# Shared products from step 65 and a merged projection path for the last batch

## The diff under test

The jobs start at step 65, not 68. The last group of values is issued at step 64, ahead of the other pieces of step 65. Two scatters of batch 1 go from step 59 to 63, behind batch 2's inverse root; batch 2's gate, routing, ranking and scatters go to later steps. In the last batch both token tiles go together: the output transposes use banks A and BB (`yy_turn`), the normalised values are transposed into one bank (`nn_turn`), and one projection fills bank A (`pproj`). The loads of the second expert matrix are at other steps.

```diff
--- before.py
+++ after.py
@@ -71,12 +71,15 @@
            "n_turn1": 24, "proj1": 27, "stats": 28, "norm": 29, "h2_turn": 31, "gate": 33, "g_turn": 34, "route": 34, "tag": 35,
            "rank": 36, "send0": 38, "send1": 38, "send2": 41, "send3": 39}
 
-BACK_SECOND = {**BACK_AT, "rank": 40, "send0": 41, "send1": 42, "send2": 43, "send3": 43}
-BACK_THIRD = {**BACK_AT, "n_turn1": 26, "proj1": 28, "stats": 29, "norm": 30, "h2_turn": 33, "gate": 34, "g_turn": 35,
-              "route": 35, "tag": 36, "rank": 37, "send0": 39, "send1": 39, "send2": 41, "send3": 41}
-BACK_LAST = {"y_out0": 10, "y_out1": 18, "spread": 18, "y_turn0": 19, "n_turn0": 19, "y_turn1": 21, "proj0": 21,
-             "n_turn1": 21, "proj1": 22, "stats": 22, "norm": 23, "h2_turn": 24, "gate": 25, "g_turn": 26,
-             "route": 26, "tag": 27, "rank": 27, "send0": 27, "send1": 29, "send2": 28, "send3": 28}
+BACK_SECOND = {**BACK_AT, "rank": 40, "send0": 41, "send1": 42, "send2": 47, "send3": 47}
+BACK_THIRD = {**BACK_AT, "n_turn1": 26, "proj1": 28, "stats": 29, "norm": 30, "h2_turn": 34, "gate": 36, "g_turn": 37,
+              "route": 39, "tag": 39, "rank": 40, "send0": 40, "send1": 40, "send2": 41, "send3": 41}
+BACK_LAST = {"y_out0": 10, "y_out1": 17, "spread": 17, "yy_turn": 18, "nn_turn": 19, "pproj": 20,
+             "stats": 20, "norm": 21, "h2_turn": 22, "gate": 23, "g_turn": 24,
+             "route": 24, "tag": 25, "rank": 25, "send0": 25, "send1": 25, "send2": 25, "send3": 25}
+BACK_NAMES = ("y_out0", "y_out1", "spread", "y_turn0", "n_turn0", "y_turn1", "proj0", "n_turn1", "proj1", "yy_turn",
+              "nn_turn", "pproj", "stats", "norm", "h2_turn", "gate", "g_turn", "route", "rank", "tag", "send0", "send1",
+              "send2", "send3")
 FIRST = FRONT_FIRST["stats"]
 
 
@@ -86,7 +89,7 @@
 WARM_BLOCKS = 2
 WARM_AT = {("qkv0", 0): 6, ("qk_turn0", 0): 4, ("qk_turn1", 0): 4, ("qkv0", 1): 8, ("qk_turn0", 1): 4,
            ("qk_turn1", 1): 7}
-JOBS = STEPS * B + 4
+JOBS = STEPS * B + 1
 
 W13_COLS = KC * 2 * HIDDEN
 W13_EARLY = 5
@@ -121,7 +124,7 @@
 PADS = -(-XS_TILES // PAD)
 
 
-W2_AT = (1, 5, 8, 12)
+W2_AT = (1, 3, 9, 11)
 EARLY_CLEAR = 9
 CLEAR_AT = range(0, 2 * (PADS - EARLY_CLEAR), 2)
 
@@ -137,9 +140,9 @@
 
     for stage, tables in (("max", [MAXIMA_AT] * B), ("front", [FRONT_FIRST, FRONT_SECOND] + [FRONT_AT] * (B - 2)),
                           ("back", [BACK_AT, BACK_SECOND, BACK_THIRD, BACK_LAST])):
-        for name in tables[0]:
+        for name in (BACK_NAMES if stage == "back" else tables[0]):
             for b in range(B):
-                if step == STEPS * b + tables[b][name]:
+                if name in tables[b] and step == STEPS * b + tables[b][name]:
                     yield stage, name, b
     for n in range(len(PARTS_W)):
         if part_at(n) == step:
@@ -158,9 +161,9 @@
 
 
 T_TURN = turns("h_turn", "qk_turn0", "qk_turn1", "m_turn0", "m_turn1", "y_turn0", "y_turn1", "n_turn0", "n_turn1",
-               "h2_turn", "g_turn", "rank")
-A_TURN = turns("qkv0", "qkv1", "proj0", "proj1")
-B_TURN = turns("qkv0", "qkv1", "gate")
+               "h2_turn", "g_turn", "rank", "nn_turn")
+A_TURN = turns("qkv0", "qkv1", "proj0", "proj1", "yy_turn", "pproj")
+B_TURN = turns("qkv0", "qkv1", "gate", "yy_turn")
 
 
 def program(nc, x, c_t, wmod, wqkv, wproj, gate, w13, w2, ident, mask, rope, ltri, iota, dest, out):
@@ -225,7 +228,7 @@
         PR = sb("PR", [P, PSLOTS, 3 * P])
         mod4 = PR[0:B, :, :].rearrange("p n q -> p (n q)")[:, 0:4 * C]
         ysb = sb("ysb", [P, 4, T])
-        rden = sb("rden", [P, HEADS])
+        rden = sb("rden", [P, TILES, HEADS])
         yn = sb("yn", [P, C])
         g8 = sb("g8", [EXPERTS, C])
         y_p = two("y", [P, KC, P])
@@ -273,6 +276,8 @@
 
         shared_y = xn[:, 0, :, :]
         hf = rb[:, :]
+        yn_last = [yn, xn[:, 1, 0, :]]
+        y_last = [w[:, 0:KC * T] for w in qk_p]
         padrow = gb_bc[:, :, :].rearrange("p b n -> p (b n)")[:, 0:ROW]
         raw = rows[:, :, :].rearrange("p i n -> p (i n)")
         wqkv_raw = raw[:, 0:KC * 3 * C]
@@ -646,6 +651,10 @@
                             act.wait_ge(S["a_full"], A_TURN["back", f"proj{(i - 1) % 2}", (i - 1) // 2] + 1)
                         nc.scalar.copy(y_p[0][:, :, :], TB[:, 0:C].rearrange("p (k q) -> p k q", k=KC))\
                           .then_inc(S["y_hi"], 1)
+                    if name == "nn_turn":
+                        for c in range(2):
+                            act.wait_ge(stack_sem[(B - 1) % 2][c], 16 * 6 * ((B - 1) // 2 + 1))
+                        nc.scalar.copy(y_last[0], TB[:, :]).then_inc(S["y_hi"], 1)
                     if name == "h2_turn":
                         nc.scalar.copy(h2(0, b), TB[:, :].rearrange("p (k q) -> p k q", k=KC)).then_inc(S["h2_hi"], 1)
                     if name == "gate":
@@ -938,11 +947,11 @@
                         i = TILES * b + int(name[-1])
                         dve.wait_ge(S["t_full"], T_TURN[key] + 1)
                         yv = TB[:, :].rearrange("p (h w) -> p h w", h=HEADS)
-                        link(VE.reciprocal(rden[:, :], yv[:, :, D]))
+                        link(VE.reciprocal(rden[:, 0, :], yv[:, :, D]))
                         if i:
                             dve.wait_ge(S["t_full"], T_TURN["back", f"n_turn{(i - 1) % 2}", (i - 1) // 2] + 1)
                         VE.tensor_tensor(yn[:, :].rearrange("p (h d) -> p h d", h=HEADS), yv[:, :, 0:D],
-                                         rden[:, :].unsqueeze(2).to_broadcast([P, HEADS, D]), ALU.mult)\
+                                         rden[:, 0, :].unsqueeze(2).to_broadcast([P, HEADS, D]), ALU.mult)\
                           .then_inc(S["t_free"], 1)
                     if name in ("n_turn0", "n_turn1"):
                         dve.wait_ge(S["y_hi"], TILES * b + int(name[-1]) + 1)
@@ -960,6 +969,30 @@
                         VE.tensor_tensor(delta[:, :], A[:, 0:C], spread[:, 2, :], ALU.mult).then_inc(S["a_free"], 1)
                         dve.wait_ge(S["a_free"], A_TURN[key] + 1)
                         VE.tensor_tensor(x_sb[:, i, :], x_sb[:, i, :], delta[:, :], ALU.add).then_inc(S["x1_ready"], 1)
+                    if name == "yy_turn":
+                        dve.wait_ge(S["t_full"], T_TURN["back", "n_turn1", B - 2] + 1)
+                        dve.wait_ge(S["rows_ready"], B - 1)
+                        for t, (bk, full, free, turn) in enumerate(((A, "a_full", "a_free", A_TURN),
+                                                                    (BB, "b_full", "b_free", B_TURN))):
+                            dve.wait_ge(S[full], turn[key] + 1)
+                            yv = bk[:, :].rearrange("p (h w) -> p h w", h=HEADS)
+                            link(VE.reciprocal(rden[:, t, :], yv[:, :, D]))
+                            VE.tensor_tensor(yn_last[t][:, :].rearrange("p (h d) -> p h d", h=HEADS), yv[:, :, 0:D],
+                                             rden[:, t, :].unsqueeze(2).to_broadcast([P, HEADS, D]), ALU.mult)\
+                              .then_inc(S[free], 1)
+                    if name == "nn_turn":
+                        dve.wait_ge(S["y_hi"], TILES * b + 1)
+                        low(y_last[1], TB[:, :], y_last[0]).then_inc(S["t_free"], 1)
+                    if name == "pproj":
+                        dve.wait_ge(S["a_full"], A_TURN[key] + 1)
+                        dve.wait_ge(S["spread_ready"], 16 * (b + 1))
+                        dve.wait_ge(S["x1_ready"], TILES * b)
+                        mine, step_x = x_sb[:, TILES * b:TILES * (b + 1), :], xn[:, 1, :, :]
+                        VE.tensor_tensor(step_x, A[:, :].rearrange("p (t n) -> p t n", t=TILES),
+                                         spread[:, 2, :].unsqueeze(1).to_broadcast([P, TILES, C]), ALU.mult)\
+                          .then_inc(S["a_free"], 1)
+                        dve.wait_ge(S["a_free"], A_TURN[key] + 1)
+                        VE.tensor_tensor(mine, mine, step_x, ALU.add).then_inc(S["x1_ready"], TILES)
                     if (stage, name) == ("back", "stats"):
                         dve.wait_ge(S["x1_ready"], TILES * (b + 1))
                         stats(1, b)
@@ -1164,6 +1197,25 @@
                     for g in range(4):
                         last = TR(TB[:, g * P:(g + 1) * P], ysb[:, g, t * P:(t + 1) * P], ident_f[:, :])
                     last.then_inc(S["t_full"], 1)
+                if name == "yy_turn":
+                    pe.wait_ge(S["y_out"], 2 * b + 2)
+                    for t, (bk, full) in enumerate(((A, "a_full"), (BB, "b_full"))):
+                        for g in range(4):
+                            last = TR(bk[:, g * P:(g + 1) * P], ysb[:, g, t * P:(t + 1) * P], ident_f[:, :])
+                        last.then_inc(S[full], 1)
+                if name == "nn_turn":
+                    pe.wait_ge(S["a_free"], A_TURN["back", "yy_turn", b] + 1)
```

(16 more changed lines are left out.)

## The computation

```python
mod = (silu(c) @ wmod)                       # sa, ca, ga, sb, cb, gb per batch
h = layernorm(x) * (1 + ca) + sa
x = x + ga * attention(h)                    # causal, RoPE, 16 heads, then @ w_proj.T
h = layernorm(x) * (1 + cb) + sb
probs = softmax(h @ gate_w.T); top 2 of 8 experts
y = sum over the top 2: prob * (silu(h @ w1.T) * (h @ w3.T)) @ w2.T
y = y + (silu(h @ sw1.T) * (h @ sw3.T)) @ sw2.T        # the shared expert, every token
return x + gb * y
```

## Where the time went without the edit

| what | value |
|---|---|
| median of 3 runs | 283.07 us (281.38 to 283.71) |
| profiled execution's own time | 281.1 us |
| its span in the trace | 279.3 us |
| PE busy | 220.4 us (79%), mean granted clock 0.918 |
| DVE busy | 195.2 us (70%) |
| ACT busy | 123.4 us (44%) |
| POOL busy | 74.0 us (27%) |

### Profiler output for the unedited kernel

How to read it: one execution, slowest core, us unless ns; L and a number is a source line. 1 busy time by engine, 2 the same in 40 slices (tenths; PEclk the granted TensorE clock), 3 DMA queues, 4 the chain that set the end, 5 groups by cost and what they waited for, 6 DMA issues and landing times.

```text
span 279.3 us, 5530 instructions
## 1 busy us (share of the span) xinstructions
PE 220.4 (79%) x1709; PEld 181.8 (65%) x1709; DVE 195.2 (70%) x566; ACT 123.4 (44%) x288; POOL 74.0 (27%) x90
## 2 busy tenths in 40 slices
PE   4988875959977997779779467987799999999600
PEld 1562454837855795567647336976799999999500
DVE  6664876775857889767785657777768776775266
ACT  4335622432653364536466435256235555565200
POOL 6021020011101111050100700282622444444472
PEclk9599999797999999999988975699999999999955
DMA  6999823773496004720803650210233343421093
GB/s 206 356 340 322 221 89 104 236 246 132 152 243 173 0 5 121 205 70 21 238 0 109 181 154 8 52 57 21 77 95 99 95 133 104 132 68 31 5 327 119
DMA packets 29973, 37.33 MB, mean 134 GB/s; under 512 B 4068, under 2 KB 24805, under 8 KB 29946
## 3 DMA queue, kind: packets, MB, share of 16 engines
q1 hardware_dynamic: 24234, 28.89, 35.5%
q0 software_dynamic: 1872, 4.23, 4.3%
q10 hardware_dynamic: 3840, 3.86, 4.2%
HBM read 16.60 MB, written 14.86 MB: 113 GB/s over the span
## 4 chain that ended last, share of the span: by engine, by line
PE 50%; DVE 23%; DMA 8%; issue 6%; POOL 5%; SPq 4%; ACT 4%; POOLq 0%; DVEq 0%; ACTq 0%
PE ST L1072 12%; PE A L1072 6%; PE Y L1072 5%; DVE rowmax L874 3%; PE Y L1125 3%; PE TB L1072 3%; SPq L434 3%; PE SQ L1250 3%; PE SQ L1111 2%; DMA arena_hi<-m_lo 2%; PE BB L1072 2%; DMA ysb<-in_wmod 2%; PE ST L1092 2%; POOL rstd L512 2%; DMA rows<-ys 2%
## 5 line engine op out<-in xcount | busy, mean ns | idle before, releaser
L874 DVE TENSOR_REDUCE rowmax<-SQ 128x2 f32<-128x256 f32 (+1 forms) x64 | 34.4, 550 | 12.4 <-PE SQ L1111 12.2
L599 ACT ACTIVATE PR<-ST 128x384 f32<-128x384 f32 x64 | 31.1, 491 | 23.8 <-PE ST L1092 23.4
L552 POOL DMA_INDIRECT ys<-V,target x23 | 22.4, 974 | 26.6 <-DVE target L1024 22.6
L1111 PE MATMUL SQ<-arena_lo,arena_hi 126*128 126x256 f32 (+1 forms) x128 | 29.1, 314 | 0.0
L515 POOL DMA_INDIRECT xs<-rows,slot x16 | 17.8, 1112 | 40.9 <-DVE slot L841 37.3
L1092 PE MATMUL ST<-arena_hi,arena_lo 128*128 128x256 f32 (+1 forms) x128 | 27.7, 299 | 0.0
L680 ACT ACTIVATE ra<-ST 128x176 f32<-128x176 f32 x39 | 12.4, 318 | 27.7 <-PE ST L1072 27.7
L527 POOL TENSOR_TENSOR ra<-ra,rb 128x256 f32<-128x256 f32 x8 | 7.8, 970 | 60.4 <-DVE rb L919 60.4
L1107 PE MATMUL SQ<-mask_b,ident_b 128*128 128x256 bf16 x64 | 18.5, 289 | 5.8 <-DVE rowmax L874 4.5
L1041 PE MATMUL ST<-ones_b 128*128 128x256 bf16 x64 | 18.4, 287 | 3.4 <-DMA arena_hi<-m_lo 2.1
L1111 PEld LDWEIGHTS SQ<-arena_lo,arena_hi 126*128 126x128 f32 x128 | 20.7, 203 | 0.0
(11 more groups left out here) (239 smaller groups left out, 659.6 us busy)
## 6 DMA issues: line engine op xcount, KB each, us to landing
wstage<-in_w SPq DMA_DIRECT2D x14, 352.0 KB
xs<-gb_bc SPq DMA_DIRECT2D x9, 520.0 KB, 9.3
xs<-gb_bc ACTq DMA_DIRECT2D x7, 520.0 KB, 4.4
PR<-xs SPq DMA_DIRECT2D x19, 130.0 KB, 2.1
arena_hi<-qk_hi SPq DMA_DIRECT2D x16, 128.0 KB, 2.9
arena_lo<-qk_hi SPq DMA_DIRECT2D x16, 128.0 KB, 2.8
spread<-mods SPq DMA_DIRECT2D x4, 384.0 KB, 4.7
wstage<-in_wmod SPq DMA_DIRECT2D x1, 1024.0 KB, 6.8
```

The lines of the kernel that those rows point to most:

```text
L552: G.indirect_dma_start(out=ys[:, :], out_offset=bass.IndirectOffsetOnAxis(ap=target[:, j % XR:j % XR + 1], axis=0), in_=yrow[:, j % YR, :] ...
L599: nc.scalar.activation(PR[:, n % PSLOTS, :], ST[n % 2][:, 0:3 * P], ACT.Exp, scale=D ** -0.5)\
L874: VE.tensor_reduce(rowmax[:, t, col:col + 2], src, AX.X, ALU.max).then_inc(S["sq_free"], 1)
L1111: last = M(bk[:, e, 0:(t + 1) * P], unit(0, b, c)[0:Q_ROWS, at + t * P:at + (t + 1) * P], unit(1, b, c)[0:Q_ROWS, at:at + (t + 1) * P], st ...
```

## Forecast, written ahead of the run

The last batch's serial chain up to the first expert rows was taken as the bound: 3.3 and 6.8 us won, together 10, less 3 and perhaps 1 given back, leaving 6 to 7; forecast 276.5 us, range 272.5 to 281.

## On the chip

Run time went up by 0.89%.

| what | before | after |
|---|---|---|
| median of 42 runs each | 282.76 us | 284.70 us |
| ratio to before, 95% interval | | 1.0089 (1.0066 to 1.0112) |
| span of the profiled execution | 279.3 us | 281.5 us |
| busy: PE, DVE, ACT, POOL | 220.4, 195.2, 123.4, 74.0 us | 222.5, 195.3, 126.2, 73.7 us |

The account below looks back on a forecast made before the run.

Parts of the forecast that it names:

- Only the moment of the first expert rows counts: From first expert rows (206.11) TensorE runs without a gap, unchanged; the gain is how much earlier that point comes.
- The values start at once: Last batch's values start at about 158, after the last exponential, instead of 161.29 behind batch 2's transposes: 3.3 us won.
- Values to statistics: Last batch, both tiles merged, without batch 2's gate and ranking between: 10.5 us in place of 17.3, 6.8 won.
- Batch 2's four scatters in the queue: GpSimd's queue: batch 2's four scatters, about 1 us each plus issue, come just before the last batch's: 3 us given back.
- Two more table loads: Routing twice amid Silu costs two more 1.28 us stretches, perhaps 1 us of it on the chain.
- The way to the other side: Batch 2's delayed gate, routing and six queued scatters cost the last batch's chain 10 us: near 284; slower by over 1%: 0.06.
- The filler might run out: TensorE beside the last batch's chain: denser feeding may win back clock, but it must not run out of filler; no size.

## Review

### Why the prediction was wrong

**The main cause.** The kernel got 0.9% slower since the expert rows could not be loaded earlier, though the chain of the last batch that leads to them had become shorter. All scatters of token rows go through one queue on GpSimd, and the trace has them in program order. In the changed kernel that queue stood still for 3.32 us, waiting for the last batch's tag (the probabilities written into the token rows), with two ready scatters of batch 2 and sums of the shared expert behind it. The last scatter ended at 201.77 us, against 200.40 before. With the tag put back ahead of the ranking (the computing of each row's slot) and nothing else touched, the kernel's ratio to before was 0.994 in place of 1.009, some 4.2 us less (280.2 us, where the kernel before had 281.1 on that chip). With the tag left late and batch 2's two scatters issued into the gap instead, the ratio was 0.991 (279.8 us, where the kernel before had 282.2). Two different edits of the same queue each take the loss away, so the queue is shown to be its cause. Of a gain over the kernel before, the second shows one (interval 0.987 to 0.995); the interval of the first reaches 1.000.

**Where the time went, in one sum.** "Statistics" are those of the last batch's norm; its "slots" are the places that the ranking gives its rows. From the statistics of the last batch to the first expert rows, changed kernel less kernel before: statistics start 6.6 us earlier (171.95 for 178.59); statistics to slots +2.0 us; slots to the last batch's first scatter +3.5 us (4.3 for 0.8); its first to its last scatter +2.5 us (two scatters of batch 2 among them, and longer ones); last scatter to first rows used -0.9 us, slack that was there. That gives +0.4 us. From there to the last down product both kernels do the same work, in 54.5 us before and 56.3 after: +1.8 us. Together +2.2 us, the difference of the spans (281.5 and 279.3).

**Step by step.**

- *Only the moment of the first expert rows counts, TensorE then runs the same to the end.* Right as a frame, but the second half was put at nothing and wasn't. The rows came 0.4 us later, and after them the kernel lost another 1.8 us: TensorE had been busy 1.62 of 5.5 us, and the next 3.5 us ran at a granted clock of 0.51, that is 1.2 in place of 2.4 GHz; one product of six matmuls took 1.76 us for 0.98. With the tag ahead of the rank the clock there was 1.00. The Trainium skill, page "TensorE: Matmul & The Clock Gate", section "What's actually happening", says that activity releases the throttle and its lack brings it back. This trace agrees, with 0.51 behind the hole. Yet not every such hole costs clock: a wait of 2.47 us in the kernel before left it at 1.00, one of 2.44 us in the kernel before with the tag made late was followed by 0.51. I had said that TensorE must not run out of filler, and had given it no price.
- *The values start at once: 3.3 us won.* Right in size: they start at 158.20, not 161.29, so 3.1 us.
- *Values to statistics 10.5 in place of 17.3 us: 6.8 won.* It took 13.75 us, so 3.5 won; this term too was mis-sized, by 3.3 us. It was sized as if the last batch were alone. TensorE had transposed the merged values by 161.1, but VectorE took them up at 162.88: ahead stood a weight part (to 162.22) and the first shared product, for which ScalarE had loaded the Silu table (160.99 to 162.28). Their transposes into bank TB then waited 1.43 us for batch 2's piece in that bank, and the projection waited from 166.87 to 168.69 behind shared products, at a granted clock of 0.57 from 165 to 169. With the shared products back at step 68 the stretch took 12.6 us, 1.1 us less, with a low clock there too. With the early start kept and the tag ahead of the rank, which comes later and can't matter here, it took 12.4 us, at a clock of 1.00 from 165 to 169. So the early start and the clock each explain about 1 us of the miss, by single executions. The rest I put down to the weight part and batch 2's pieces, by their order in the trace; no run took them away.
- *Batch 2's four scatters in the queue: 3 us given back.* This is the step that failed and turned the gain into a loss. The queue gave back 6 us in all (3.5 and 2.5), and the hole behind it in TensorE's work the 1.8 us above. I had counted the scatters and not what they wait for. The diff shows the cause: the new list of names has the rank ahead of the tag, and a list that only looks like one of names is the order in which VectorE works. The last batch ranks, builds the whole table of expert tiles and then tags. In the kernel before, with this one swap put in, the time rose from 282.2 to 284.4 us (ratio 1.011, interval 1.005 to 1.017); whether by the queue or by a slower clock further up, its trace leaves open.
- *Two more table loads, perhaps 1 us on the chain.* Nearly right. With batch 2's exponential replaced by Silu, so that its loads are gone, the stretch from the inverse root of the last batch's norm to the last scatter fell by 1.5 us (25.6 to 24.1, tag ahead in both). It is one execution of each. The Trainium skill, page "ScalarE: Activation LUTs", section "What ACT_TABLE_LOAD costs", gives 1283 ns for the load and 1380 ns of drain on top. The load is 1.28 us here; of the drain the trace shows nothing: the copy ends at 179.87, the load runs from 179.89 and the exponential starts at 181.18, so a switch costs 1.3 us here, and the measurement decides.
- *The way to the other side: batch 2's late pieces put 10 us back on the chain.* The side was right and the time near (284.7 for 284), but by luck in part: six scatters did queue together, yet what held them was a late tag, and having batch 2's gate and routing early again did not help. With batch 2's pieces back at their old steps the kernel took 288.7 us (ratio 1.032): they then cut into the last batch's merged projection, and its root starts at 178.0, not 173.2.
- *The filler might run out.* TensorE did run idle ahead of the rows, but the early start is not to blame for the loss: with the shared products from step 68 again it took 285.6 us (1.021).

So of the 6 to 7 us forecast only a part was there: repaired in the order of two names the change is worth about 0.6% (ratio 0.987 to 1.000), and with the scatters regrouped 0.9% (0.987 to 0.995), which is 2 to 3 us. The queue is thus the cause of the loss, but not of the whole distance to the forecast. Most of the rest is, by the sum, the 3.3 us missed in the stretch from values to statistics. Both repairs together were not tried.

### What to carry to other kernels

Where pieces of one step are issued in the order of a list, read a diff of that list as a change of every engine's program, and check which piece feeds a queue that others stand in. For an in-order queue of scatters, count not only its entries but the last wait of each, and put what is ready ahead of what waits. A hole in front of a full TensorE costs its own length, and can cost a slower clock after it: here 1.8 us on top, while with the scatters regrouped a wait of 2.3 us at the same place was followed by a clock of 1.00.

### What the runs showed of the hardware

A scatter of 128 rows holds GpSimd for 0.97 to 1.07 us and the next starts 0.30 us later, so eight of them are about 10 us of queue; now and then one takes 1.3 to 2.0 us. The data of the scatter that started at 200.80 in the changed kernel landed 2.48 us later. Single executions of one kernel lie further apart here than most of the effects looked for (276.8 to 283.2 us with the tag ahead of the rank), and the profiled executions end their last attention exponential anywhere from 157.2 to 161.4 us, so parts of traces were compared from a common event on, not by absolute time.
